# A delta-rule recurrence in two alternating halves, with the queries' sums on TensorE

**Profile.** How to read it: one execution, slowest core, us unless ns; L and a number is a source line. 1 busy time by engine, 2 the same in 40 slices (tenths; PEclk the granted TensorE clock), 3 DMA queues, 4 the chain that set the end, 5 groups by cost and what they waited for, 6 DMA issues and landing times.

```text
span 3063.4 us, 25102 instructions
## 1 busy us (share of the span) xinstructions
PE 1425.0 (47%) x7334; PEld 782.2 (26%) x7334; DVE 2882.0 (94%) x2975; ACT 1030.0 (34%) x2541; POOL 1140.8 (37%) x1262
## 2 busy tenths in 40 slices
PE   1979999991000299899998990000002320010001
PEld 0434444440000155455555550000001210000000
DVE  7189999999999999999999999999999999999995
ACT  3545555521000166566665664234440000000000
POOL 5141113200488511521124117998886650020002
PEclk9999999995555599999999995555555565555555
DMA  6458533331243543233433334334534460020001
GB/s 168 137 183 285 157 98 95 94 115 33 74 142 101 171 154 111 83 111 126 149 105 94 110 140 87 57 68 96 121 69 126 144 203 29 9 74 0 0 0 55
DMA packets 305585, 319.58 MB, mean 104 GB/s; under 512 B 33908, under 2 KB 282520, under 8 KB 301224
## 3 DMA queue, kind: packets, MB, share of 16 engines
q1 hardware_dynamic: 280872, 284.35, 29.9%
q0 software_dynamic: 24576, 33.64, 5.5%
HBM read 179.26 MB, written 138.63 MB: 104 GB/s over the span
## 4 chain that ended last, share of the span: by engine, by line
DVE 94%; PE 3%; issue 1%; DMA 1%; SPq 0%; POOL 0%; ACT 0%; POOLq 0%; ACTq 0%; DVEq 0%
DVE work L1350 11%; DVE delta L1353 10%; DVE work L1339 10%; DVE d_ps L1343 10%; DVE work L1334 9%; DVE work L1346 9%; DVE d_ps L1355 4%; DVE wu L1314 2%; DVE work L1310 2%; DVE work L1366 2%; DVE work L1365 2%; DVE work L1285 2%; DVE work L1348 1%; DVE work L1222 1%; PE h_ps L535 1%
## 5 line engine op out<-in xcount | busy, mean ns | idle before, releaser
L689 PE MATMUL y_ps<-wo_sb,og 128*128 128x256 f32 x128 | 46.3, 497 | 1123.3 <-POOL og L1074 1111.9
L1350 DVE TENSOR_TENSOR work<-work 128x1024 f32<-128x1024 f32 x256 | 320.0, 1250 | 8.8
L1339 DVE TENSOR_TENSOR work<-d_ps,wu 128x1024 f32<-128x1024 f32 x256 | 313.5, 1225 | 8.7
L1353 DVE TENSOR_REDUCE delta<-work 128x256 f32<-128x1024 f32 x256 | 312.3, 1220 | 8.8
L689 PEld LDWEIGHTS y_ps<-wo_sb,og 128*128 128x128 f32 x128 | 30.5, 252 | 1134.7 <-POOL og L1074 636.3
L1343 DVE TENSOR_REDUCE d_ps<-work 128x64 f32<-128x1024 f32 x256 | 311.8, 1218 | 0.3
L666 PE MATMUL y_ps<-wp,passing 128*128 128x256 f32 x1248 | 311.0, 392 | 0.6 <-ACT passing L827 0.6
L1346 DVE TENSOR_TENSOR work<-d_ps,qg 128x1024 f32<-128x1024 f32 x256 | 311.0, 1215 | 0.0
L1334 DVE TENSOR_REDUCE work<-work 128x64 f32<-128x1024 f32 x256 | 309.5, 1209 | 0.3
L1023 POOL TENSOR_SCALAR svar<-ssq 128x1 f32<-128x1 f32 x156 | 77.0, 493 | 581.8 <-ACT junk L810 580.2
L535 PE MATMUL h_ps<-xT,wp 128*128 128x512 f16 x1152 | 260.9, 385 | 0.0
(11 more groups left out here) (233 smaller groups left out, 3656.4 us busy)
## 6 DMA issues: line engine op xcount, KB each, us to landing
qkv_scratch<-passing SPq DMA_DIRECT2D x96, 256.0 KB, 2.5
kqv<-qkv_scratch SPq DMA_DIRECT2D x24, 1024.0 KB, 9.5
xs_scratch<-rowpair SPq DMA_DIRECT2D x39, 514.0 KB, 4.4
xT<-xs_scratch SPq DMA_DIRECT2D x39, 514.0 KB, 4.9
wp<-w_scratch SPq DMA_DIRECT2D x39, 512.0 KB
wp<-in_w SPq DMA_DIRECT2D x39, 512.0 KB
ys_scratch<-y_sb SPq DMA_DIRECT2D x78, 256.0 KB, 2.8
x_in<-in_x SPq DMA_DIRECT2D x128, 128.0 KB, 2.5
```

The source lines that it names most:

```text
L1339: a = step(V.tensor_tensor(pw, s_b, wu[:, n, :, 0:DH].rearrange("p (o c) i -> p o c i", o=1).broadcast_to(JCI), ALU.mult))
L1350: f = step(V.tensor_tensor(po, kg[:, n, :, :].rearrange("p (o i) c -> p o i c", o=1).broadcast_to(JIC), bc_mid(uj[:, n, :, :], DH), ALU.mult))
L1353: g = step(V.tensor_reduce(delta[:, :].rearrange("p (j i) -> p j i", j=DH), po, AX, ALU.add))
```

**Timings so far.**

| what | before |
|---|---|
| median of 3 runs | 3066.21 us (3063.95 to 3070.66) |
| the profiled execution, its time / its span | 3065.11 us / 3063.4 us |
| VectorE (DVE) busy | 2882.0 us, 94% |
| TensorE (PE) busy / weight loads (PEld) | 1425.0 us, 47% / 782.2 us |
| ScalarE (ACT) busy | 1030.0 us, 34% |
| GpSimd (POOL) busy | 1140.8 us, 37% |
| the chain that ended last | DVE 94%, PE 3%, the rest 1% or less each |
| first scatter / first and last experts' transposes | 804.0 us / 1052.8 and 1818.7 us |
| last output of VectorE (`o_out`, L1380) starts | 3031.4 us |

**Reference program.**

```python
xn = _layernorm(x, axis=-1)
# attention branch, per sequence and head; Q and K normalised, S0 = 0
def step(S, inp):
    qt, kt, vt, at, bt = inp
    v_hat = jnp.einsum('bij,bi->bj', S, kt)
    err = vt - v_hat
    S = at[:, None, None] * S + bt[:, None, None] * (kt[:, :, None] * err[:, None, :])
    o = jnp.einsum('bij,bi->bj', S, qt)
    return (S, o)
...
O = O * lax.rsqrt(jnp.mean(O * O, -1, keepdims=True) + EPS) * rms_w[None, :, None, :]
s = (O * sigmoid(silu(xn @ Wgd) @ Wgu)) @ Wo
# experts branch: softmax gates, the two best of 8, LN and gelu inside each expert
g = _silu(_layernorm(experts(xn) + xn) * ln_g + ln_b)
out = x + s * g
```

**Change tried.** The state and `v_hat` move from PSUM to SBUF. A chunk's products and sums are made for the two halves of the state's 16 columns, one half's steps between the other's; the second half of a chunk is finished between the steps of the next chunk. The product with the queries stays whole and goes to a ring of two buffers of four chunks in SBUF; TensorE sums it there by sixteen multiplications with the identity into PSUM, once per four chunks, and VectorE copies the sums out at least four chunks later. Where in TensorE's stream each of the 64 groups of four stands is fixed by tables. The routing comes later in block 1, and stores and loads of the recurrence stand elsewhere in SyncE's stream. To make room, several buffers share memory (`x_in`, `xn_row`, `rowpair`, `y_sb`), and `finish` uses `wu` as its scratch.

```diff
-MID = 21
+MID = 27
+QG = 4
+NQ = NCH // QG
+Q_UNITS = {44: 1, 48: 2, 52: 3, 61: 4, 64: 5, 68: 6, 72: 7, 80: 8, 109: 9, 115: 10, 121: 11, 125: 12, 129: 13, 134: 14}
+Q_SCATTER = 21
+Q_HALVES = {0: 22, 2: 23, 4: 24, 16: 25, 18: 26, 19: 27, 21: 28, 23: 29, 25: 30, 27: 31, 29: 32, 41: 33, 43: 34, 45: 35, 47: 36, 49: 37,
+            50: 38, 52: 39, 54: 40, 66: 41, 68: 42, 70: 43, 72: 44, 74: 45, 76: 46}
+Q_NORM = 58
+Q_LAST = {4: 59, 9: 60, 14: 61, 19: 62, 24: 63, 29: 64}
...
+        state_sb = sb("state_sb", [P, DH, DH])
+        v_hat_sb = sb("v_hat_sb", [P, DH, CH])
+        prod_q = sb("prod_q", [P, 2, QG * CSQ])
...
-        d_ps = ps("d_ps", [P, HT])
-        state = d_ps[:, 0:DH * DH].rearrange("p (j i) -> p j i", j=DH)
-        v_hat = d_ps[:, DH * DH:DH * DH + DH * CH].rearrange("p (j c) -> p j c", j=DH)
+        q_ps = ps("q_ps", [P, HT])
...
# TensorE
+            def queries(upto):
+                while nq[0] < upto:
+                    q = nq[0]
+                    src = prod_q[:, q % 2, :].rearrange("p (x i) -> p x i", i=DH)
+                    pe.wait_ge(s["pq_full"], QG * (q + 1))
+                    if q > 0:
+                        pe.wait_ge(s["q_free"], q)
+                    for i in range(DH):
+                        last = nc.tensor.matmul(q_ps[:, 0:QG * DH * CH], ident[:, :], src[:, :, i], start=i == 0, stop=i == DH - 1)
+                    last.then_inc(s["q_full"], 1)
+                    nq[0] = q + 1
...
                     unit(tau, w)
+                    queries(Q_UNITS.get(tau * UNITS + w, 0))
...
+            queries(2 * NQ - 1)
             pe.wait_ge(s["sel_ready"], 1)
...
+            queries(Q_SCATTER)
             rows_in(0)
...
                 expert_out(u)
+                queries(Q_HALVES.get(u, 0))
...
             pe.wait_ge(s["tables_done"], 1)
+            queries(Q_NORM)
             for n in range(NG):
...
                 last.then_inc(s["s_full"], 1)
+                queries(Q_LAST.get(n, 0))
...
# VectorE
-            def reduce_q(n):
-                return step(V.tensor_reduce(oj[:, n, :, :], pq, AX, ALU.add))
+            def w_prod(n, h):
+                chain_done(at_s[h])
+                at_w[h] = step(V.tensor_tensor(pw[h], bc_mid(st[h], CH),
+                                               wu[:, n, :, 0:DH].rearrange("p (o c) i -> p o c i", o=1).broadcast_to(CJI), ALU.mult))
...
+            def next_state(n, h):
+                chain_done(at_d[h])
+                dve.wait_ge(s["pq_full"], at_q[0])
+                at_s[h] = step(V.scalar_tensor_tensor(out=st[h], in0=st[h], scalar=gq[:, n, CH - 1:CH], in1=dl[h],
+                                                      op0=ALU.mult, op1=ALU.add))
+            def q_prod(tau, n):
+                c = tau * NCH + n
+                g, k = c // QG, c % QG
+                chain_done(max(at_s[0], at_s[1]))
+                dst = prod_q[:, g % 2, k * CSQ:(k + 1) * CSQ].rearrange("p (j c i) -> p j c i", j=DH, c=CH)
+                V.tensor_tensor(dst, bc_mid(state, CH),
+                                qg[:, n, :, :].rearrange("p (o c) i -> p o c i", o=1).broadcast_to([P, DH, CH, DH]),
+                                ALU.mult).then_inc(s["pq_full"], 1)
+                at_q[0] = c + 1
+            def q_take(tau, m):
+                dve.wait_ge(s["q_full"], tau * NQ + m + 1)
+                V.tensor_copy(oj[:, m * QG:(m + 1) * QG, :, :].rearrange("p n j c -> p (n j c)"),
+                              q_ps[:, 0:QG * DH * CH]).then_inc(s["q_free"], 1)
+            def second_half(n, part):
+                if part == 0:
+                    ku_prod(n, 1)
+                elif part == 1:
+                    ku_sum(n, 1)
+                else:
+                    next_state(n, 1)
             def chunk(tau, n):
-                s_b = bc_mid(state, CH)
+                if n % QG == 0 and n >= 2 * QG:
+                    chain_done(at_o[1])
+                    q_take(tau, n // QG - 2)
+                w_prod(n, 0)
+                if n > 0:
+                    second_half(n - 1, 0)
+                w_sum(n, 0)
+                if n > 0:
+                    second_half(n - 1, 1)
+                u_of(n, 0)
+                if n > 0:
+                    second_half(n - 1, 2)
+                ku_prod(n, 0)
+                q_prod(tau, n)
+                w_prod(n, 1)
+                ku_sum(n, 0)
+                w_sum(n, 1)
+                next_state(n, 0)
+                u_of(n, 1)
...
+                q_take(tau, NQ - 2)
                 chain_done(cn[0])
...
+                q_take(tau, NQ - 1)
+                dve.wait_ge(s["q_free"], (tau + 1) * NQ)
+                pre_done(pre(V.tensor_tensor(oj, oj, acc, ALU.add)))
...
                         for hf in range(4):
                             gating(hf)
+                    if tau == 1 and n == NCH - 1:
                         dispatch()
```

More of the change, by code:

```diff
@@ L115, in bass_delta_moe @@
         w_mean = sb("w_mean", [P, E * KC])
-        x_in = sb("x_in", [P, RING, D])
-        xn_row = sb("xn_row", [P, RING, D])
+        row_flat = sb("row_flat", [P, RING * 2 * XW])
+        x_in = row_flat[:, 0:RING * D].rearrange("p (r d) -> p r d", r=RING)
+        xn_row = row_flat[:, RING * D:2 * RING * D].rearrange("p (r d) -> p r d", r=RING)
+        rowpair = row_flat[:, :].rearrange("p (r a w) -> p r a w", r=RING, a=2)
         xhl = sb("xhl", [P, RING, 2 * D], F16)
-        junk = sb("junk", [P, 2, HID], F16)
+        junk = sb("junk", [P, D], F16)
+        junk_e = xhl[:, 0:2, :]
         stat = sb("stat", [P, RING, 6])
-        rowpair = sb("rowpair", [P, RING, 2, XW])
+        zeros = sb("zeros", [P, XW])
         xT_flat = sb("xT", [P, 2 * 2 * KC * B * (HALO + TB)], F16)
@@ L133, in bass_delta_moe @@
         logits = sb("logits", [P, NG, E])
-        og = sb("og", [P, KC, B * TB])
-        og_parts = og[:, :, :].rearrange("p k c -> p (k c)").rearrange("p (n c) -> p n c", n=4)
+        o_out = sb("o_out", [P, DH, TB])
+        og_parts = o_out[:, :, :].rearrange("p j t -> p (j t)").rearrange("p (n c) -> p n c", n=4)
+        og = wp_flat[:, 2 * KC * B * TB:4 * KC * B * TB].bitcast(F32).rearrange("p (k c) -> p k c", k=KC)
         shifted = og_parts[:, 0, :].rearrange("p (g e) -> p g e", e=E)
@@ L161, in bass_delta_moe @@
         qg = sb("qg", [P, NCH, CH, DH])
-        work = sb("work", [P, 2 * DH * TB + 3 * CH * DH * DH])
+        state_sb = sb("state_sb", [P, DH, DH])
+        state = state_sb[:, :, :]
+        v_hat_sb = sb("v_hat_sb", [P, DH, CH])
+        v_hat = v_hat_sb[:, :, :]
+        work = sb("work", [P, 2 * DH * TB + CH * DH * DH])
         kg = work[:, 0:DH * TB].rearrange("p (n i c) -> p n i c", n=NCH, i=DH)
@@ L167, in bass_delta_moe @@
         prod_w = tmp[:, 0:CSQ]
-        prod_q = tmp[:, CSQ:2 * CSQ]
-        outer = tmp[:, 2 * CSQ:3 * CSQ]
+        outer = prod_w
+        prod_q = sb("prod_q", [P, 2, QG * CSQ])
+        q_flat = prod_q[:, :, :].rearrange("p h x -> p (h x)")
         oj = kg
-        o_out = sb("o_out", [P, DH, TB])
         norm2 = sb("norm2", [P, 2, TB])
@@ L204, in bass_delta_moe @@
         act_sb = passing[:, 2 * HID:2 * HID + 2 * MC * 2 * P].rearrange("p (a m t) -> p a m t", a=2, m=MC)
-        y_sb = sb("y_sb", [P, 2, 2, D])
+        y_sb = row_flat[:, 0:4 * D].rearrange("p (u c d) -> p u c d", u=2, c=2)
         fstat = sb("fstat", [P, RING, 6])
-        s_sb = y_sb[:, 0, :, :]
+        s_sb = xT_flat[:, 0:4 * D].bitcast(F32).rearrange("p (a d) -> p a d", a=2)
         oT_v = wp_flat[:, 0:2 * KC * B * TB].bitcast(F32).rearrange("p (g b t) -> p g b t", g=KC, b=B)
@@ L231, in bass_delta_moe @@
         u_full u_free gd_ready stage_out0 stage_out1 stage_out2 stage_out3
-        heads_in heads_free prepared chain o_ready o_out
+        heads_in heads_free prepared chain pq_full q_full q_free o_ready o_out
         gmax gexp dgate sel_ready pre_full ddisp pos_ready et_ready
@@ L248, in bass_delta_moe @@
         xe_in_s, w1_e_s, w2_e_s, y_out_s = ring("xe_in", 2), ring("w1_e", 2), ring("w2_e", 2), ring("y_out", 2)
-        N_CONST = 10 + len(CONSTS)
+        N_CONST = 10
         N_IN = 9
@@ L260, in bass_delta_moe @@
         wqkv_raw = kq_flat[:, TAPS * 3 * D:(TAPS + KC) * 3 * D].rearrange("p (k c) -> p k c", k=KC)
[L261 to L266, removed]
+        wtap = q_flat[:, 0:3 * D]
+        wgd_raw = q_flat[:, 3 * D:3 * D + KC * P].rearrange("p (k c) -> p k c", k=KC)
+        wab_raw = q_flat[:, 3 * D + KC * P:3 * D + KC * P + KC * 2 * H].rearrange("p (k c) -> p k c", k=KC)
+        brow32 = q_flat[0:E, 1100:1100 + HID + D]
+        brow16 = q_flat[0:E, 2048:2048 + HID + D].bitcast(F16).rearrange("p (h c) -> p h c", h=2)
         w1_raw = o_out[:, :, :].rearrange("p j t -> p (j t)").rearrange("p (s h) -> p s h", s=4)
-        w1_ctr = og_parts[:, 3, :]
+        w1_ctr = q_flat[:, 3072:3072 + HID]
         w1_parts = work[:, 0:2 * KC * HID].bitcast(F16).rearrange("p (s h k c) -> p s h k c", s=2, h=2, k=KC)
```

(105 more changed lines are left out.)

19 lines of the change are left out of this document (8 added, 11 removed).

**Estimate beforehand.** It took the second path, experts near 2,080, normalisation 470 us, seven blocks at 38 us to 2,815 and some 20 us more, to set the end, with VectorE's 2,800 to 2,870 about as long: 2,830 us, between 2,755 and 2,930.

**After the run.** Change in run time: +7.7%.

| what | before | after |
|---|---|---|
| median | 3065.98 us | 3298.73 us |
| ratio, 95% interval | | 1.0771 (1.0741 to 1.0801) |
| profiled execution's span | 3063.4 us | 3297.5 us |

The account below looks back on a forecast made before the run.

Parts of the forecast that it names:

- The price of a group: TensorE's 64 groups of sixteen products: 8 us a group at double the pace of [rows 3], 16 us at that pace.
- the higher pace: TensorE's groups: double the pace at which two products of that size took 2.05 us at the last stage's start.
- The other way, named and held unlikely: TensorE, behind the experts, late to groups; VectorE waits over 4 us at 64 copies; 7 us gives about 3,250; slower 0.05.
- that rival: TensorE late to its groups, VectorE waiting over 4 us at each of 64 copies; chance of slower 0.05.
- VectorE's chunk: VectorE's recurrence: a chunk falls from 7.86 us to 6.75 to 7.35 us, 0.5 to 1.1 less.
- the upper half of the saving: VectorE's 256 chunks: saving 130 to 285 us, likelier the upper half, so VectorE would end near 2,800 to 2,870.
- The second path: TensorE's groups delay experts to 2,080, normalisation to 2,550; seven last-stage blocks at 38 us give 2,815; end near 2,830.

**Why the prediction was wrong.**

The main cause, outright: the change gives TensorE 64 groups of sixteen multiplications, and each takes 13.9 us, because the operand that they read beside the identity, the moving one, is every sixteenth number of the ring (64 bytes apart). With the same numbers stored side by side, and nothing else of the schedule changed, a group takes 7.0 us in the stages where TensorE is full, and the kernel 3042.9 us instead of 3298.7. The 256 us between them are more than the 233 us that the change cost. With the spacing kept and only eight of the sixteen multiplications done, a group takes 7.0 us too, and the kernel 3038.7 us. The 256 us can be seen to arise, in starts and ends in us:

| what | before | the change | operands side by side | that, and later places in the last stage |
|---|---|---|---|---|
| last projection with the convolution starts | 678 | 870 | 776 | 781 |
| first scatter starts | 804 | 965 | 871 | 876 |
| experts' output products, first start | 1067 | 1242 | 1159 | 1163 |
| experts' output products, last start | 1843 | 2393 | 2140 | 2140 |
| first gate product of the last stage | 2320 | 2918 | 2661 | 2669 |
| VectorE's last output starts | 3031 | 3176 | 2922 | 2945 |
| span | 3063 | 3298 | 3044 | 2978 |

Of the groups, 14 stand among the projections and 25 among the experts, where TensorE has hardly any idle time to take them in. At 6.9 us more each that is 97 and 172 us; the two stages shrink by 94 and 170 us when the operands lie side by side, and all that follows moves with them.

- **The price of a group.** The prediction took 8 us at the higher pace, from output products of the same 128x256 shape. Those rows read neighbouring numbers. This is the step that failed, and it alone turned the sign: 7.0 us is what the shape costs, and 13.9 is what the spaced reads made of it. The clock was not the reason: one group took 13.86 us at a granted clock of 1.00, and one behind idle time 13.94 us at 0.85. The Trainium skill, "Advanced Engine Details and Errata", section "SBUF Cachelines", says that SBUF has lines of 16 bytes and that a different line at every access costs. 64 bytes are such a step, and the trace agrees: 0.43 us per instruction against 0.22; other steps were not tried, so the 16 bytes are not shown here.
- **The other way, named and held unlikely.** The prediction named TensorE coming late, so that VectorE waits over 4 us at each of 64 copies, as the strongest way to a slower kernel, and gave slower a chance of 0.05. It came so: 290 us of waits at 39 copies, 4.5 us over the 64, plus 67 us once for the routing, where VectorE waits for ScalarE, which stands behind the longer projections. VectorE's last output starts 145 us later than before, although it has 177 us less to do, and the last stage then goes on for 120 us, which that rival did not have. The chance was too small because the price was read from rows that did not share the operand's layout.
- **VectorE's chunk** was forecast at 6.75 to 7.35 us with its share of the copy. Where nothing holds it up it takes 6.68 us, and 6.77 with a quarter of the copy's 0.34 us: right, at the low end. By its own sum the upper half of the saving, 207 to 285 us, puts the end at 2,781 to 2,859 us and not at 2,800 to 2,870; nothing hangs on that. Nearly all of the gain is the sum moved away: with the sums back on VectorE and the halves kept a chunk takes 7.81 us against 7.86. The likely reason, an estimate by the rows' starts: the waits of some 0.1 us each that the halves hide are given back by eight short instructions at 0.60 us where four at 1.13 us would do.
- **The second path.** The mechanism was right: the experts, the normalisation and the last stage set the end once TensorE carries the groups. But with the operands side by side, and so with a price even under the assumed 8 us in the full stages, the kernel took 3,043 us, not 2,830. The experts ended at 2,140 us instead of 2,080, the normalisation took 521 us instead of 470, and seven blocks of the last stage 362 us instead of 266: 207 us in all. The experts' stage itself grew by 205 us, as forecast (200), but it started at 1,159 us instead of 1,067, while by the prediction's numbers only some 30 us were allowed. The change's later place for the routing was not priced, and it is enough for that delay: with no group on TensorE at all the projections ended as before, and the first scatter still started at 873 us instead of 804, the experts' output products at 1,169. The last stage was priced at its pace before, 38 us per block; with groups between its tiles TensorE waited there for VectorE, 75 us from 2,660 us on, and a block took 52 us. With the last stage begun two groups earlier and the last eight groups further apart, a block took 36 us, that wait fell to 16 us, and the time from 3,043 to 2,979 us. Why the normalisation took longer was not tried.
- **The state in SBUF.** This move was not priced at all. Without any group on TensorE the kernel took 3097.1 us with the state in SBUF and 3031.1 us with it in PSUM: 66 us for the place of 320 numbers per partition. With it in SBUF GpSimd is busy for 1,362 us and with it in PSUM for 1,107, and the last two blocks of VectorE fall from 382 and 400 us to 363 and 365. The Trainium skill, "SBUF — State Buffer", section "SBUF: two separate sides", says that VectorE instructions with two SBUF inputs and GpSimd ones that read SBUF lock a shared pair of ports against each other for a whole instruction. These runs agree: a VectorE difference of 32 elements that takes 0.20 us elsewhere took up to 2.36 us with both operands in SBUF and never over 0.21 us with one in PSUM.

What stays open: the best run, with operands side by side and the later groups, takes 2,979 us and so lies above the prediction still. There VectorE waits 61 us for sums and 61 us for the routing, and its state is in SBUF; these were not taken away together, so how far the three add up was not tried. What the shared buffers and the moved loads and stores cost was not tested by itself either. With the state back in PSUM, the sums on VectorE and all other moves kept, the kernel is 1.2% faster than before, so on VectorE's path, which sets the end there, they cost less than is gained otherwise; but the normalisation took 586 us against 477 before, with GpSimd waiting 96 us for its rows, and that would count where the second path sets the end.

**What to carry to other kernels.**

Price an instruction by a row with the same access pattern, not only the same shape: a moving operand at a step of 64 bytes doubled the cost of f32 multiplications here, and the layout of the buffer was free to choose, since the writer's cost did not change. When work goes to an engine whose stream is full in some stages, add it up stage by stage, and look at what waits in program order behind each piece: fixed places in one engine's stream become waits where another engine has not yet done the work they stand for, and later places for eight of the 64 groups were worth 64 us here. Moving a tile from PSUM to SBUF is a change of its own: look at what GpSimd does meanwhile.

**What the runs showed of the hardware.**

A read step of 64 bytes on TensorE's moving operand doubled the time of an f32 multiplication with 256 columns (13.86 us for 32 instructions against 7.01), with VectorE writing the neighbouring buffer in both cases. The spaced multiplications took as long at a lower granted clock (13.94 us for the 32 at 0.85), the neighbouring ones did not (9.84 us at 0.71). VectorE wrote the same product into rows of 64 neighbouring numbers, 1 KB apart, at the same cost as into 1,024 neighbours (1,258 and 1,250 ns). And with VectorE's state in SBUF instead of PSUM, GpSimd's busy time was higher by 255 us, although its instructions were as many (1,260).
